# Moving four convolution heads from ScalarE plus VectorE to VectorE alone

### Which function is being tuned?

```python
xn = _layernorm(x)                      # x: (8, 4096, 1024)
x = x + _L0_attn_ref(xn, ...) + _L0_ffn_ref(xn, ...)
# attention: q, k, v = split(xn @ Wqkv), 8 heads of 128
#   tele: softmax over the positions s, s-1, s-2, s-4, ... s-4096, times v
#   conv: depthwise causal convolution of v with 7 taps (conv_w)
#   low:  linear attention with elu(q)+1, elu(k)+1, over the whole sequence
#   xn + (tele + conv + low) @ Wo
# feed-forward: sigmoid(xr @ W_r.T) * (relu(xk @ W_k.T)**2 @ W_v.T)
```

### What does the change do?

Heads 4 to 7 are computed by `emit_conv_head` on VectorE, one after each of the four sums `s1_p`. ScalarE has no tap products any more. The sigmoid of the next stage, which writes the buffer `s1_rg`, no longer waits for the last head of the stage before.

```diff
             sg_w = [("pe", rmm)]
-            if m < 2 and st > 0:
-                sg_w.append(("dve", convh_done[st - 1][7]))
...
             W("gpsimd", (lambda st, rt, g=g: lambda e: e.dma_start(
                 out=p_sp[st, :, rt, :], in_=s1_p[:, rt % 2, :]))(st, rt),
                 waits=[("dve", pas_arr[rt]), ("d_p", 16 * g)], inc="d_p", amt=16)
-        for ch in (4, 5, 6, 7):
-            emit_conv_head_act(st, ch, pl.val["pe"])
+
+            emit_conv_head(st, 4 + rt)
```

### What did one profiled run look like?

How to read it: one execution, slowest core, us unless ns; L and a number is a source line. 1 busy time by engine, 2 the same in 40 slices (tenths; PEclk the granted TensorE clock), 3 DMA queues, 4 the chain that set the end, 5 groups by cost and what they waited for, 6 DMA issues and landing times.

```text
span 2531.8 us, 33491 instructions; the slowest of 8 cores (2508.8 to 2531.8 us)
## 1 busy us (share of the span) xinstructions
PE 1442.2 (57%) x10400; PEld 811.0 (32%) x10400; DVE 1377.6 (54%) x2064; ACT 813.8 (32%) x1152; POOL 119.1 (5%) x137
## 2 busy tenths in 40 slices
PE   0078576674776746857677044546374736455474
PEld 0034233232342323423334022415161615234261
DVE  0354563754646636566345483847465574737465
ACT  0033341533424334234252331314151514223141
POOL 0001001010010100101001000000000000000000
PEclk9998688885887867878788567878686868777697
DMA  8510312203113022041211613122130404041210
GB/s 146 107 59 9 125 42 67 75 26 104 63 33 110 26 83 84 1 125 42 75 51 36 164 33 98 37 88 46 45 89 5 130 0 126 9 114 21 91 36 34
DMA packets 75237, 168.14 MB, mean 66 GB/s; under 512 B 38080, under 2 KB 38208, under 8 KB 69952
## 3 DMA queue, kind: packets, MB, share of 16 engines
q1 hardware_dynamic: 59632, 100.98, 13.9%
q0 software_dynamic: 15440, 65.02, 9.8%
HBM read 113.55 MB, written 67.11 MB: 71 GB/s over the span
## 4 chain that ended last, share of the span: by engine, by line
PE 39%; DVE 19%; DMA 16%; ACT 12%; issue 10%; SPq 1%; DVEq 1%; ACTq 0%; POOL 0%; POOLq 0%
DVE s_zb L1020 8%; PE PS L465 7%; PE PS L545 4%; PE PS L604 4%; PE PS L575 4%; ACT s_rg L304 4%; DMA p_sp<-s_p 3%; DMA s_p<-p_sp 3%; PE PS L896 3%; DMA s_vr<-vt_sp 2%; PE PS L1053 2%; PE PS L900 2%; PE PS L634 2%; PE PS L945 2%; PE PS L1056 2%
## 5 line engine op out<-in xcount | busy, mean ns | idle before, releaser
L465 PE MATMUL PS<-s_xnfm,s_wq 128*128 128x512 bf16 x1536 | 374.5, 405 | 176.9 <-ACT s_vh L488 165.4
L916 DVE RECIPROCAL s_rr<-PS 128x512 f32<-128x512 f32 x64 | 214.9, 3358 | 122.9 <-PE PS L900 122.8
L465 PEld LDWEIGHTS PS<-s_xnfm,s_wq 128*128 128x128 bf16 x1536 | 155.7, 103 | 392.7 <-issue 237.6
L963 ACT ACTIVATE s_er<-PS,s_con 128x768 bf16<-128x768 f32 (+5 forms) x256 | 226.3, 887 | 160.0 <-PE PS L948 159.9
L945 PE MATMUL PS<-s_q,s_kr 128*128 128x128 bf16 x1288 | 183.9, 229 | 111.6 <-DMA s_q<-q_sp 94.1
L1020 DVE RECIPROCAL s_zb<-s_zb 128x1024 f32<-128x1024 f32 x32 | 209.6, 6551 | 36.7 <-ACT s_zb L1015 36.7
L304 ACT ACTIVATE s_rg<-s_vh,s_cw 128x512 bf16<-128x512 bf16 x192 | 129.6, 715 | 221.4 <-DVE s_cv L294 95.8
L280 DVE SCALAR_TENSOR_TENSOR s_cv<-s_vh,s_cw,s_cv 128x512 bf16<-128x512 bf16 x192 | 178.9, 932 | 21.1 <-DVE s_cv L280 1.4
L948 PE MATMUL PS<-s_id,s_mlog 128*128 128x128 bf16 x1288 | 184.9, 229 | 0.0
L896 PE MATMUL PS<-s_er,s_vr 128*128 128x128 bf16 x1288 | 118.1, 224 | 90.4 <-ACT s_er L963 61.8
L945 PEld LDWEIGHTS PS<-s_q,s_kr 128*128 128x128 bf16 x1288 | 131.6, 103 | 118.1 <-issue 115.7
(11 more groups left out here) (106 smaller groups left out, 2069.1 us busy)
## 6 DMA issues: line engine op xcount, KB each, us to landing
s_xa<-x SPq DMA_DIRECT2D x32, 512.0 KB, 5.3
s_xb<-x SPq DMA_DIRECT2D x32, 512.0 KB, 4.8
p_sp<-s_p POOLq DMA_DIRECT2D x32, 512.0 KB, 4.2
s_p<-p_sp SPq DMA_DIRECT2D x32, 512.0 KB, 9.9
y<-s_p SPq DMA_DIRECT2D x32, 512.0 KB, 4.5
q_sp<-s_qk POOLq DMA_DIRECT2D x8, 1024.0 KB, 4.1
k_sp<-s_qk POOLq DMA_DIRECT2D x8, 1024.0 KB, 4.2
vt_sp<-s_vt POOLq DMA_DIRECT2D x8, 1024.0 KB, 8.8
```

The source lines that it names most:

```text
L465: last = e.matmul(bank(bsel, 0, 512), s1_wq[:, kc, 128 * m:128 * (m + 1)], s1_xnfm[:, kc, 1:513], start=(kc == 0), stop=(kc == 7), skip_gr ...
L916: cinc(e.reciprocal(s2_rr[:, 512 * half:512 * half + 512], PS[:, 512 * (6 + half): 512 * (6 + half) + 512]))
L963: return e.activation(s2_er[:, eslot, 0:128 * n], src, AF.Exp, bias=s_con[:, 0:1], scale=s_con[:, 1:2])
```

### What were the times without the change?

| | before |
|---|---|
| time, median of 2 runs (range) | 2543.67 us (2540.8 to 2546.55) |
| profiled execution: time; span of its slowest core | 2533.39 us; 2531.8 us |
| busy: TensorE matmul, VectorE, ScalarE, GpSimd | 1442.2, 1377.6, 813.8, 119.1 us |
| TensorE idle before line 465, of it to ScalarE's copies of v | 176.9 us; 165.4 us |
| VectorE idle before line 725, of it to the spills | 81.7 us; 67.1 us |
| ScalarE tap products (line 304), 192 of them | 129.6 us |
| VectorE fused tap of heads 0 to 3 (line 280): least, median, mean, most | 750, 752, 932, 1625 ns |

### Did it help?

The edit saved 2.9% of the run time.

| | before | after |
|---|---|---|
| median of all runs | 2541.35 us (10 runs) | 2472.37 us (11 runs) |
| ratio of undisturbed runs | | 0.9705, 95% interval 0.9668 to 0.9743 |
| profiled execution: time; span of its slowest core | 2533.39; 2531.8 us | 2468.84; 2467.2 us |
| median span of the 8 cores in it | 2524.1 us | 2445.1 us |

The medians hold some runs in which one die was disturbed; the ratio leaves those out.

A forecast was written before the change was run, and what follows sets the result against it. The prediction took VectorE to bound each stage: 8.8 us of waits filled less 2.5 us for longer heads, 6.3 us over 8 stages, about 50 us off 2543.7 us. It predicted 2492 us, range 2472 to 2514 us.

The forecast's parts named there:

- TensorE's long stall: At a stage's end TensorE stands 23.70 us while ScalarE's taps delay copying v; most of it goes, without being the gain.
- the terms of one stage: First sum to last head: two spill waits filled, 8.8 us, less 2.5 us for longer VectorE heads; 6.3 us gained.
- The fused taps of the moved heads: Heads 4 to 7 on VectorE: each fused tap should take its undisturbed 0.75 us, GpSimd having only transfers to issue.
- that the k part starts only when VectorE is through: After layer norm and mixing: VectorE works without pause, k part starts at 657.43 us after 0.34 us idle; others wait there.
- The sum: Whole kernel: 6.3 us a stage over 8 stages, about 50 us, counting only what VectorE gains.
- The slower case: Sums at stage's end: waits move with the sums, only longer heads remain, 8 x 2.5 = 20 us, giving 2564 us.

### Why was the prediction right in its mechanism and short in its sum?

**The main cause.** The kernel became faster by 3% (ratio 0.9705, 75 us, where the forecast had about 50) because VectorE's waits for spills went. Before, the third and fourth of a stage's four sums waited for a buffer that was being written to HBM, 67.1 us in the first sweep, while four convolution heads stood behind them in VectorE's program. The changed kernel has no such wait. With one head after each sum the spill lands while the head runs. Moving the heads without changing their engine gave the same gain (ratio 0.9689); changing the engine without moving them gave none (0.9982, 72.5 us of waits); giving the sums two more buffers (and the x that they read a third one), with the heads as they were, gave it too (0.9698).

**Right: that TensorE's long stall was not the gain.** The forecast said that TensorE and ScalarE would run ahead and wait again before the k part (the stretch that begins with VectorE's first minimum for elu(k)), since VectorE leads a stage. TensorE's idle time fell by 103 us, from 176.9 to 74.0 us, and 67.8 us of what is left is a wait for the copies of q and k, which had been 10.2 us. With the taps left on ScalarE and only the waits for spills removed, TensorE stood for 119.0 us there and the kernel was as fast. With the taps taken off ScalarE and the heads left behind the sums, TensorE's wait for v fell from 165.4 to 79.2 us and nothing was gained that can be measured.

**Right: the terms of one stage.** The forecast was 8.8 us of waits filled, less 2.5 us for longer heads, 6.3 us a stage. From first sum to last head a steady stage (one with a layer norm for the next) fell from 38.5 to 31.8 us, by 6.7 us. The longer heads show as the difference between the changed kernel and the one with ScalarE's heads in the same place: 31.8 - 29.0 = 2.8 us. The fused taps of the moved heads ran undisturbed, as forecast: wherever the timeline of the changed kernel shows the six of one such head in one row, they take 5.02 or 5.03 us, as in an undisturbed head before.

**Wrong: that the k part starts only when VectorE is through, taken from one stage for all eight.** That step failed. The sum put the time that VectorE waits before the k part at nothing. The row it rested on showed 0.34 us of idle time there, the least of the eight stages. Over the eight stages VectorE waited 31.7 us there for ScalarE's copies (7.1 us of it in the first stage, which no convolution head precedes), as the line's own record of waits shows for the kernel before:

```profile
L502 DVE TENSOR_SCALAR s_rg<-s_qk x64: 285/286/296, 166.3 to 1323.7; 128x512 bf16<-128x512 bf16 x64
its engine sat idle before it (us, times) until:
  ACT s_qk L488: 31.7, 8
```

and after:

```profile
L502 DVE TENSOR_SCALAR s_rg<-s_qk x64: 283/286/296, 167.2 to 1266.4; 128x512 bf16<-128x512 bf16 x64
its engine sat idle before it (us, times) until:
  ACT s_qk L488: 10.9, 2
```

After, only the waits of the first stage (8.4 us) and the last (2.5 us) are left. The largest piece of the difference lies in the last stage, which has no layer norm for a next one, so that VectorE comes to the k part 15 us earlier than in other stages and there ScalarE and TensorE led. VectorE's timeline in that stage, before:

```profile
1292.54 0.17 DVE L453 COPY carry_xn<-s_xnfm 128x8 bf16<-128x8 bf16 x1
...
1308.71 0.29 DVE L502 TENSOR_SCALAR s_rg<-s_qk 128x512 bf16<-128x512 bf16 x1 [16.00 <-ACT s_qk L488]
```

and after:

```profile
1249.07 0.17 DVE L453 COPY carry_xn<-s_xnfm 128x8 bf16<-128x8 bf16 x1
...
1251.73 0.29 DVE L502 TENSOR_SCALAR s_rg<-s_qk 128x512 bf16<-128x512 bf16 x1 [2.48 <-ACT s_qk L488]
```

From the start of the mixing to the k part, that one stage gave 29.7 - 16.1 = 13.6 us of the gain, and it is here that freeing ScalarE pays: the wait stayed at 15.86 us when only the place of the heads was changed, and fell to 2.46 us when only their engine was. The six steady stages gave 15.3 - 14.7 = 0.6 us each in the layer norm and 15.2 - 13.6 = 1.6 us before the k part, 13 us in six, that the sum did not have, and lost 0.7 us each, 4 us in six, in the rest of the step (95.0 us before, 95.7 us after). What the sum did have, from first sum to last head, came to 6 x 6.7 + 3.7 in the step into the last stage + 8.2 on the way to the second sweep = 52 us, near its 50. In all 52 + 14 + 13 - 4 = 75 us, against 74.7 measured in the first sweep.

**What the move to VectorE is worth by itself.** Set against the kernel with the heads between the sums but ScalarE's taps kept, the changed kernel loses 155.8 - 154.3 = 1.5 us in each of six steps and 34.4 - 31.3 = 3.1 us on the way to the second sweep, and gains 136.8 - 126.2 = 10.6 us in the last stage: 12.1 against 10.6 us, nothing on balance (ratios 0.9689 and 0.9705). The gain of the change is its place.

**The slower case** of the forecast, that the waits might move with the sums and leave only longer heads, did not come about: idle time for spills before the sums is 0 us after, and 4.0 us, for another transfer, when buffers are added.

The Trainium skill, in Perfetto Trace Analysis, Optimization Strategy, says that the same gap repeating on the engine that should be saturated can mean that memory for the next tile is lacking, through the number of buffers or the size of tiles. The trace agrees: the gap of 8 us a stage before the sums (67.1 us over eight) went when two buffers were added.

### What carries over to other kernels?

When an engine waits for a buffer to be written out and has independent work later in its own program, put that work into the wait, or add a buffer; look for the longest idle time of the engine that leads the stage, and not for the longest of all (TensorE's 23.7 us a stage was worth nothing here in six steps of seven). Before a saving of one stage is multiplied, read the wait of the gating line over all stages, and take the first and last ones by themselves: a stage that lacks part of the work can have another engine in the lead.

### What was not expected of the hardware?

TensorE's new wait has a price in clock that happened to be hidden. Windows of the kernel after (core 5; busy time and count of TensorE, its weight loads, VectorE, ScalarE and GpSimd, then granted clock, share of DMA, GB/s), before the wait, in it, and behind it:

```profile
602.60:617.50 14.90, 14.14 (x65) 6.17 (x64) 12.11 (x32) 6.45 (x12) 0.53 (x1) 1.00 0.51 176
617.50:634.10 16.60, 3.81 (x16) 1.43 (x16) 13.93 (x22) 3.85 (x6) 0.53 (x1) 0.86 0.15 63
634.10:642.20 8.10, 8.07 (x28) 3.18 (x29) 4.74 (x17) 3.31 (x6) 0.00 (x0) 0.66 0.01 3
```

After a stretch in which TensorE was busy for 3.81 of 16.60 us the granted clock stood at 0.66, a mixture of its two levels of 2.4 and 1.2 GHz, where it had been 1.00. The next 24 matmuls took 8.02 us (334 ns each); before the change the corresponding 24 took 5.61 us (234 ns each). The old stall had a price too: in it the granted clock was 0.61, and 0.91 over the 30.7 us behind it. The k part as a whole did not become longer (27.6 us before, 27.7 us after, from its first minimum to the first convolution head). TensorE was through with k at 642.15 us and the part lasted to about 659 us; the waits inside it were VectorE's for ScalarE's exponentials (65.1 us before, 67.1 us after, before the maximum of each head), so these two engines set its pace.
